# Expert mixtures: routing weights spread by DMA through DRAM, SiLU in place in PSUM, two up banks, no loop turns

**Profile.** The page is one execution under the profiler, slowest core; times in us unless marked ns, Lnnn a source line. Parts: engine busy times, 40 slices in busy tenths (PEclk is TensorE's granted clock), DMA queues, the critical chain, the costliest instruction groups (busy, mean ns, idle before and its releaser), DMA issues. The chain is left out here.

```text
span 3362.6 us, 52375 instructions
## 1 busy us (share of the span) xinstructions
PE 2851.2 (85%) x18496; PEld 1995.9 (59%) x18496; DVE 1971.4 (59%) x3496; ACT 1637.7 (49%) x3743; POOL 1108.4 (33%) x881
## 2 busy tenths in 40 slices
PE   7988988986767768999897898796899899995998
PEld 4755656663333337777565565584677577773876
DVE  4645655554776665555565555576545477775543
ACT  4456655555443335554665555553444423323544
POOL 1232213222433335555221322341455200001655
PEclk9999999998888889999999999897899999996999
DMA  4000000000000000000100000000000000000000
GB/s 198 2 1 1 1 1 1 2 1 1 0 0 0 0 0 1 0 0 8 69 1 1 1 1 2 1 2 1 1 1 0 1 1 1 1 1 1 1 0 13
DMA packets 1945, 26.84 MB, mean 8 GB/s; under 512 B 320, under 2 KB 320, under 8 KB 960
## 3 DMA queue, kind: packets, MB, share of 16 engines
q1 hardware_dynamic: 1728, 23.97, 1.7%
HBM read 22.92 MB, written 1.05 MB: 7 GB/s over the span
## 5 line engine op out<-in xcount | busy, mean ns | idle before, releaser
L420 POOL TENSOR_TENSOR e_hr<-e_hidden,e_hh 128x512 fp32r<-128x512 f32 x392 | 505.6, 1291 | 387.4 <-ACT e_hh L384 387.2
L434 DVE TENSOR_TENSOR e_acted<-e_acted,e_share 128x512 f32<-128x512 f32 x304 | 209.1, 688 | 360.0 <-PE e_share L357 319.2
L1385 POOL TENSOR_TENSOR l_turnedby<-l_turnedby,l_straight 128x512 f32<-128x512 f32 x128 | 200.2, 1564 | 564.8 <-DVE l_turnedby L1432 564.8
L398 ACT ACTIVATE e_acted<-e_gate 128x512 f32<-128x512 f32 x328 | 196.2, 598 | 389.1 <-PE e_gate L261 389.1
L895 ACT ACTIVATE t_probs<-t_sc,t_negmax 65x256 f32<-65x256 f32 (+2 forms) x384 | 164.2, 436 | 318.4 <-DVE t_negmax L994 317.4
L412 POOL TENSOR_TENSOR e_wr<-w_experts,e_wh 128x384 fp32r<-128x384 f32 (+1 forms) x66 | 80.0, 1212 | 595.3 <-ACT e_wh L377 595.3
L442 DVE TENSOR_TENSOR e_hidden<-e_acted,e_up 128x512 f32<-128x512 f32 x328 | 225.4, 687 | 66.9 <-PE e_up L261 51.7
L384 ACT ACTIVATE e_hh<-e_hidden 128x512 fp32r<-128x512 f32 x392 | 244.7, 624 | 16.8 <-DVE e_hidden L442 12.2
L1895 POOL TENSOR_TENSOR m_hc<-m_state,m_c 128x1024 f32<-128x1024 f32 x64 | 151.2, 2364 | 239.2 <-DVE m_state L1962 183.1
L1425 DVE TENSOR_TENSOR l_straight<-l_proj,l_cos 128x512 f32<-128x512 f32 x128 | 88.5, 692 | 241.2 <-ACT l_sq L1341 241.2
L1320 ACT ACTIVATE l_size<-l_size 128x512 f32<-128x512 f32 x128 | 80.9, 632 | 263.5 <-DVE l_size L1413 263.5
(11 more groups left out here) (284 smaller groups left out, 7107.1 us busy)
## 6 DMA issues: line engine op xcount, KB each, us to landing
w_experts<-w_h_dram SPq DMA_DIRECT2D x1, 6208.0 KB, 18.1
w_experts<-w_e_dram SPq DMA_DIRECT2D x1, 6144.0 KB, 36.6
w_f<-w_f_dram SPq DMA_DIRECT2D x1, 3213.0 KB, 16.0
w_d<-w_d_dram SPq DMA_DIRECT2D x1, 2568.5 KB, 22.5
X<-x_dram SPq DMA_DIRECT2D x1, 1024.0 KB, 6.5
out_dram<-X SPq DMA_DIRECT2D x1, 1024.0 KB, 3.9
w_k<-w_k_dram SPq DMA_DIRECT2D x1, 842.5 KB, 4.4
w_a<-w_a_dram SPq DMA_DIRECT2D x1, 838.0 KB, 9.1
```

What stands on the lines that cost most here:

```text
L398: act.activation(out[:, n % 2, :], gate_ps[:, n % 2, :], func, **bias).then_inc(done, 1)
L420: pool.tensor_tensor(hid_rest[:, n % 3, :], hidden[:, n % 2, :], hid_high[:, n % 3, :].bitcast(F32), ALU.subtract)\
L434: dve.tensor_tensor(acted[:, n % 2, :], acted[:, n % 2, :], share_ps[:, :], ALU.mult)\
L1385: pool.tensor_tensor(turned_by[:, u % 2, :], turned_by[:, u % 2, :], straight[:, u % 2, :], ALU.add)\
```

**Timings so far.**

| | before |
|---|---|
| time, median of 3 | 3365.66 us |
| profiled execution, its own time | 3364.37 us |
| its span | 3362.6 us |
| PE busy | 2851.2 us (85%) |
| DVE busy | 1971.4 us (59%) |
| ACT busy | 1637.7 us (49%) |
| POOL busy | 1108.4 us (33%) |
| mean granted TensorE clock | 0.932 |
| share matmuls (L355, L357) | 240 pairs, first at 1264.5 us, last at 3316.4 us |
| units with a routing weight (L434) | 304 of 376 gated units |
| instruction fetch (q8, q14) | 217 packets, 2.87 MB |

**Reference program.**

```python
def moe_block(x, router_w, Wg, Wu, Wd):                  # stage M
    rw = jax.nn.softmax(hs @ router_w, axis=-1)
    top_w, sel = jax.lax.top_k(rw, TOP_K)
    for e in range(N_EXPERTS):
        w_e = jnp.where(sel == e, top_w, 0.0).sum(axis=-1)
        ye = jax.nn.silu(hs @ Wg[e]) * (hs @ Wu[e]) @ Wd[e]
        out = out + w_e[:, None] * ye
```

**Patch.** The two matmuls, `share_ps`, and the split of the weights into high and rest go. The gate writes its E rows of weights into one half of a two-part tile `spread`; SyncE stores them to DRAM and loads, for each run of lots with the same experts, the row of the expert into all its partitions (8 loads of 128 partitions in M; 22 different ones in each H, 14 of which are made of two loads). SiLU of a weighted unit writes over its gate product in PSUM, and VectorE reads it there and writes `acted`. The freed bank makes `up_ps` double. The gate product waits for `hidden` of two units before, not `acted`; the up product waits for nothing any more. The loops, the opening block and the closing block become one block. GpSimd gets two waits on `down_done`. The `gate` function loses two 128x2048 zeroings, and the subtraction that made the rest part.

```diff
+    def landed(i):
+        return 16 * sum(len(spreads[j][0]) for j in range(i % 2, i + 1, 2))
...
-        spread = net.sbuf("e_spread", [P, 2, P], F32R, ctx=ctx) if n_exp else None
-        up_ps = net.psum("e_up", [P, GROUP], ctx)
-        share_ps = net.psum("e_share", [P, GROUP], ctx)
+        up_ps = net.psum("e_up", [P, 2, GROUP], ctx)
...
+                @block.sync
+                def _(sp):
+                    sp.dma_start(net.share_dram[0:experts, :], spread[0:experts, 1, :]).then_inc(s.share_out, 16)
+                    sp.wait_ge(s.share_out, 16)
+                    for i, (rows, _, _) in enumerate(spreads):
+                        if i >= 2:
+                            sp.wait_ge(s.weighted, spread_units[i - 2])
+                        for a, b, expert in rows:
+                            sp.dma_start(spread[a:b, i % 2, :],
+                                         net.share_dram[expert:expert + 1, :].to_broadcast([b - a, TOK]))\
+                              .then_inc(s.share_odd if i % 2 else s.share_even, 16)
...
+                for n, (e, g, k) in enumerate(units):
+                    if n >= 2:
+                        pe.wait_ge(s.hidden, n - 1)
+                    three(gate_ps[:, n % 2, :], w_high[:, b, k, 0:P], w_rest[:, b, k, 0:P],
+                          cut(x_high, g), cut(x_rest, g), True, True).then_inc(s.gate_ready, 1)
+                    if n >= 3:
+                        down(n - 3)
+                    if gated:
+                        three(up_ps[:, n % 2, :], w_high[:, b, k, P:2 * P], w_rest[:, b, k, P:2 * P],
+                              cut(x_high, g), cut(x_rest, g), True, True).then_inc(s.up_ready, 1)
...
+                        out = gate_ps if e in spread_of else acted
+                        act.activation(out[:, n % 2, :], gate_ps[:, n % 2, :], func, **bias).then_inc(s.acted, 1)
...
+                    if n >= 3:
+                        pool.wait_ge(s.down_done, n - 2)
...
+                    if e in spread_of:
+                        i = spread_of[e]
+                        dve.wait_ge(s.share_odd if i % 2 else s.share_even, landed(i))
+                        dve.tensor_tensor(acted[:, n % 2, :], gate_ps[:, n % 2, :], cut(spread[:, i % 2, :], g),
+                                          ALU.mult).then_inc(s.weighted, 1)
...
-            if turns > 1:
-                with nc.Fori(0, turns) as i:
-                    turn(i)
-            else:
-                turn(0)
...
-                act.wait_ge(s.zeroed, 1)
-                act.activation(high[0:E, :], turned[:, :], ACT.Copy).then_inc(s.copied, 1)
+                act.activation(share, turned[:, :], ACT.Copy)
...
-                dve.tensor_scalar(high[:, :], src[:, :], 0.0, None, ALU.mult).then_inc(s.zeroed, 1)
-                dve.tensor_scalar(rest[:, :], src[:, :], 0.0, None, ALU.mult).then_inc(s.zeroed, 1)
...
-                dve.tensor_tensor(rest[0:E, :], turned[:, :], high[0:E, :].bitcast(F32), ALU.subtract)
...
-            mixture(net, G, X, net.w("e", "w"), [(N_EXP // taken, taken * halves, 2, column)], high, rest, also=H)
+            mixture(net, G, X, net.w("e", "w"), [(2, ((0, P, e // halves),)) for e in range(N_EXP * halves)], spread,
+                    N_EXP, also=H)
...
-            mixture(net, H, X, net.w("h", "w"), [(turns, routed // turns, 1, columns), (1, LOTS2 - routed, 1, None)],
-                    high, rest)
+            mixture(net, H, X, net.w("h", "w"),
+                    [(1, rows(lot) if lot * P < ROUTED else None) for lot in range(LOTS2)], spread, E2)
```

More of the change, by code:

```diff
@@ L55 @@
     "e": dict(w=N_EXP * FFN * 3),
-    "h": dict(w=LOTS2 * P * 3, expert=ROUTED),
+    "h": dict(w=LOTS2 * P * 3),
     "g": dict(gate=E2, bias=E2),
@@ L205, in norm, with mixture @@
         nc.all_engine_barrier(sems_to_clear=span(s))
-def mixture(net, src, dst, weights, phases, share_high=None, share_rest=None, also=None, func=ACT.Silu,
-            gated=True, gate_bias=None, up_bias=None, out_bias=None):
+def mixture(net, src, dst, weights, sets, spread=None, experts=0, also=None, func=ACT.Silu, gated=True, gate_bias=None,
+            up_bias=None, out_bias=None):
     nc = net.nc
     s = net.signals("exp", [
-        "zeroed", "closed", "high_done", "rest_done", "w_high", "w_rest", "gate_ready", "up_ready", "share_ready",
-        "acted",
-        "weighted", "hidden", "hidden_high", "hidden_rest", "down_done", "added"])
+        "zeroed", "closed", "high_done", "rest_done", "w_high", "w_rest", "gate_ready", "up_ready", "acted",
+        "share_out", "share_even", "share_odd", "weighted", "hidden", "hidden_high", "hidden_rest", "down_done", "added"])
     groups = TOK // GROUP
     W = (3 if gated else 2) * P
-    n_exp = share_high is not None
-    most = max(lots for _, _, lots, _ in phases)
+    most = max(lots for lots, _ in sets)
+    units = [(e, g, k) for e, (lots, _) in enumerate(sets) for g in range(groups) for k in range(lots)]
+    N = len(units)
+    first_lot = [sum(lots for lots, _ in sets[:e]) for e in range(len(sets))]
+    first_unit = [groups * lot for lot in first_lot] + [N]
+    spreads, spread_of = [], {}
+    for e, (_, rows) in enumerate(sets):
+        if rows is not None:
+            if not spreads or spreads[-1][0] != rows:
+                spreads.append([rows, e, e])
+            spreads[-1][2] = e
+            spread_of[e] = len(spreads) - 1
+    spread_units = [sum(1 for e, _, _ in units if e in spread_of and spread_of[e] <= i) for i in range(len(spreads))]
+    def landed(i):
+        return 16 * sum(len(spreads[j][0]) for j in range(i % 2, i + 1, 2))
     with ExitStack() as ctx:
@@ L248, in cut @@
             return t[:, g * GROUP:(g + 1) * GROUP]
-        def zero_sum(pe, start):
-            for g in range(groups):
-                if start:
-                    pe.wait_ge(s.high_done, g + 1)
[L255 to L276, removed]
@@ L278, in add_sums @@
-        def add_sums(dve):
-            if also is not None:
-                for g in range(groups):
-                    dve.tensor_tensor(cut(dst, g), cut(dst, g), cut(also, g), ALU.add).then_inc(s.added, 1)
-            dve.wait_ge(s.closed, 1)
-            for g in range(groups):
-                if also is not None:
-                    dve.wait_ge(s.added, g + 1)
-                if out_bias is None:
-                    dve.tensor_tensor(cut(dst, g), cut(dst, g), out_ps[:, g, :], ALU.add)
-                else:
-                    dve.scalar_tensor_tensor(out=cut(dst, g), in0=out_ps[:, g, :], scalar=out_bias,
-                                             in1=cut(dst, g), op0=ALU.add, op1=ALU.add)
@@ L294, in mixture @@
[L294 to L382, removed]
-                                act.wait_ge(s.down_done, n - 2)
-                            act.activation(hid_high[:, n % 3, :], hidden[:, n % 2, :], ACT.Copy)\
-                               .then_inc(s.hidden_high, 1)
-                        take_weights(0)
-                        if opens:
-                            split_high(act)
-                        for n, (e, g, k) in enumerate(units):
-                            act.wait_ge(s.gate_ready, n + 1)
-                            if n >= 2:
-                                act.wait_ge(s.hidden if gated else s.hidden_rest, n - 1)
-                            out, done = (acted, s.acted) if gated else (hidden, s.hidden)
-                            lot = e * lots + k
-                            bias = {} if gate_bias is None else {"bias": gate_bias[:, lot:lot + 1]}
-                            act.activation(out[:, n % 2, :], gate_ps[:, n % 2, :], func, **bias).then_inc(done, 1)
-                            if not gated:
-                                high(n)
-                            elif n >= 1:
-                                high(n - 1)
-                            if n % per_set == 2 and e + 1 < sets:
-                                take_weights(e + 1)
-                        if gated:
-                            high(N - 1)
-                    @block.gpsimd
-                    def _(pool):
-                        def rest_weights(e):
-                            pool.wait_ge(s.w_high, e + 1)
-                            pool.tensor_tensor(w_rest[:, e % 2, 0:lots, :].rearrange("p k w -> p (k w)"),
-                                               weights_of(i, e),
-                                               w_high[:, e % 2, 0:lots, :].rearrange("p k w -> p (k w)").bitcast(F32),
-                                               ALU.subtract).then_inc(s.w_rest, 1)
-                        rest_weights(0)
-                        for n, (e, g, k) in enumerate(units):
-                            pool.wait_ge(s.hidden_high, n + 1)
-                            pool.tensor_tensor(hid_rest[:, n % 3, :], hidden[:, n % 2, :],
-                                               hid_high[:, n % 3, :].bitcast(F32), ALU.subtract)\
```

(218 more changed lines are left out.)

**Outcome.** Run time went down by 4.9%.

The changed kernel takes 3200.14 us (median of four runs, 3199.84 to 3201.39) against 3364.82 us before (median of four): a ratio of 0.9508, 95% interval 0.9497 to 0.952. It is faster by 4.9%, some 165 us.

The account below looks back on a forecast made before the run. TensorE was taken to bound the mixtures before and after, then with nine matmuls, 2.04 us a unit. Savings of 109 + 60 + 15 - 12 = 172 us gave 3194 us, between 3165 and 3245 us, chance 0.93 faster.

Parts of the forecast that it names:

- The share pairs: Inside the mixtures' turns: 240 pairs (64 in M, 88 in each H) all lie on TensorE's path, about 109 us saved.
- The step that missed: In the mixtures: GpSimd, 1.29 us a unit plus a weight split every fourth, stays under TensorE's 2.04 us a unit.
- The turn boundaries and blocks: Seven turn boundaries in M and H, about 60 us; opening and closing blocks plus gates' passes, perhaps 15 us in all.
- The DMA: Before each stage's first hidden tile: first weights' trip to DRAM and back costs 4 us more a stage, 12 us.
- the later loads stay hidden: In M and H: 1,024 KB lands in 6.5 us; in H its buffer comes free 10.2 us before it is needed.
- The route by which it could have ended slower: Loads of 13 us pace the 44 lots of the two H, adding 211 us, about 3405 us; chance of slower 0.05.

**Why the prediction came out right, and which step of it missed.**

The changed kernel takes 3200.14 us against 3364.82 us; 3194 us was forecast. The gain has two main causes of the same size: 480 matmuls that spread the routing weights are gone from the engine that sets the pace, and the eleven block boundaries inside the mixtures are gone. They are told apart by the run that put the two share matmuls of each pair back but kept one block per mixture: it took 3284.5 us. From 3368.3 us beside it down to that, 84 us, is the single block; from there to 3200.1 us, another 84 us, is the routing weights' way around TensorE. SiLU in place and the gates' shorter work changed along with this second half and were not run apart. The sum came out near, but with errors that went against each other.

**The share pairs.** The forecast took the whole price of the 240 pairs of matmuls that spread the routing weights, 109 us, since TensorE was full inside a turn. That the pairs lie on the path was right: in M, 64 pairs were priced at 29.0 us and the mixture lost 27.1 us (297.1 to 270.0). In each H, 88 pairs were priced at 39.9 us and only 26.8 and 27.7 us came. Together 81.6 us (between the first split of a mixture's input and the first addition of its sums, as all figures of a mixture here).

**The step that missed** is the sentence that GpSimd, with 1.29 us a unit and a weight split every fourth one, stays under the 2.04 us of a unit of nine matmuls. As a share of time that holds (70.41 us busy of 100 in H), but the split of a lot's weights has a deadline. In GpSimd's order it stands behind the rest part of a hidden tile, which ends at 2374.36 us where the weights' high part is ready at 2373.40; it takes 1.02 us, and must be done by the first gate product of the next lot. With units of 2.49 us it was in time; with 2.04 us it is late at nearly every change of lot in H (23 times in the first H; two of these, between the lots of the shared expert, were late before as well): from one lot's first gate product to the next are 8.64 us (2375.43 to 2384.07) instead of 4 x 2.04 = 8.16. TensorE then starts 420 matmuls in 100 us, not 443. With a third buffer for the split weights and the split made one unit earlier, the same stretch has 443 again, each H falls from 225.8 and 225.1 us to 212.9 and 213.0, and the kernel to 3170.1 us. From the 252.6 us of the first H with the share matmuls to 212.9 are 39.7 us: the full price of 88 pairs.

**The turn boundaries and blocks.** The forecast had 8.7 us for each of seven boundaries between turns (60 us) and 15 us for opening and closing blocks and the gates' passes, 75 us. The single block alone gave 40.8 us in M, 20.7 and 21.4 us in H: 82.8 us inside the mixtures. The trace of the kernel before prices the seven, by the time from one turn's first gate product to the next one's less its matmuls at 0.226 us: 10.1, 10.9 and 10.8 us in M, 8.8 and 7.6 us in the first H, 9.4 and 7.8 us in the second, some 65 us. The one price taken from H was too low for M. Some 17 us are then left for the opening and closing blocks; that remainder is worked out and not run apart. The forecast gave the loss to draining, barrier, refilling and the lower clock. In the rows the longest part is the refilling: at the end of a turn of M TensorE stands idle for 5.79 us, until a table load of ScalarE (1.28 us), the copy of the weights' high part and GpSimd's split of the first lot (1.80 us) are done, one after another, in the new block. In one block the split of the next lot is made while the last one runs.

**The DMA.** The forecast charged 4 us a stage, 12 us, for the way of the first weights through DRAM and back. From the split of the input to the first hidden tile it is 7.3 us in M and 8.2 and 7.9 us in the two H (the first two are 1262.43 - 1255.15 and 2309.12 - 2300.97) against 5.6, 6.6 and 6.5 us with the share matmuls: 1.3 to 1.6 us a stage, some 5 us. That the later loads stay hidden was right. They land after 4.7 us (1,024 KB, median) and after 8.8 us at most, VectorE waits for none of them, and with all but the first two loads of each mixture left out the kernel took 3201.7 us, no different.

**The sum.** The forecast was 109 + 75 - 12 = 172 us. Measured were 81.6 us for the pairs, in which the late split and the first loads (5 us) are already counted, and 82.8 us for the block: 164.4 us. Without the loads the pairs gave some 87 us and not 109, 22 us less; the late split, worth 25 us in the two H of which some 2 us were lost before the change too, accounts for it. This missed wait was largely made up by two terms mis-sized the other way, 7 us for the DMA and 8 us for the blocks: that the sum ended within 8 us of the forecast is in part luck. The route by which it could have ended slower, loads of 13 us that pace the lots, did not come near: medians of 4.4 to 6.8 us, the longest 8.8 us.

**The second up bank**, made from the PSUM bank that the share matmuls left free, was not priced apart in the forecast, and gives nothing: with one bank for the up product the kernel took 3198.8 us.

**What to carry to other kernels.**

Where one engine is full and never waits, taking instructions off it gives their whole price, but only until the next deadline: list not just how busy each other engine would be in the shorter period, but when each tile that is made once per lot or per block must be ready. A loop turn that ends in a drain and a barrier has a price that the profile shows as missing instructions around it (50 matmuls where 88 fit); here the eleven places where one block ended and the next began (five in M, three in each H) were worth as much as 480 matmuls. Look at what ends the wait after the barrier: here it was the first lot's weights, made only in the new block. Preparing them before the turn ends should win part of it back within a loop; no run here shows that. A value that is the same on all partitions can come by a broadcasting load instead of a matmul, if it is loaded a buffer ahead.

**What the runs showed of the hardware.**

- The label "issue" hid a semaphore wait. In the kernel after, PE e_gate is said to wait for issue 12 times in 100 us; at the starts read from the timeline it lies 0.09 to 0.10 us behind the end of the GpSimd split, and with the split earlier the gaps are gone (443 matmuls in 100 us).
- 127 GB/s of loads into SBUF, 1 MB for every lot, slow no engine measurably: PE starts 420 matmuls in 100 us with them and 417 without.
- A load's size did not set its time to landing. The page after has 1,024 KB in 4.7 us; of the two loads issued together for a lot that lies in two experts, 896 and 128 KB took 5.4 and 4.4 us, 640 and 384 KB 6.2 and 6.8 us:

```profile
spread<-share_dram SPq DMA_DIRECT2D x8, 384.0 KB, 6.8
...
spread<-share_dram SPq DMA_DIRECT2D x8, 128.0 KB, 4.4
```

- GpSimd needs 1.29 us for the subtraction of 128x512 that makes a hidden tile's rest part, where VectorE does the same subtraction on the input in 0.68 us: 1.9 times as long. The Trainium skill, "GPSIMD Engine Reference", section "3.1 Elementwise — side-by-side cycle accounting", has a ratio of 1.96 for an addition of two float32 tensors of N = 2048; the trace agrees in kind.
